# Layer 2's attention weights built transposed, as the larger of two separable products

### What is the reference?

```python
def _L2_gnn_ref(h, adj, W, a):
    Wh = jnp.einsum('bnd,de->bne', h, W)          # N = 1024 nodes, D = 128
    a_src, a_dst = (a[:D_out], a[D_out:])
    s_i = Wh @ a_src
    s_j = Wh @ a_dst
    e = jax.nn.leaky_relu(s_i[:, :, None] + s_j[:, None, :], negative_slope=ALPHA)   # ALPHA = 0.2
    e = jnp.where(adj == 0, -jnp.inf, e)
    attention = jax.nn.softmax(e, axis=-1)
    return jnp.einsum('bij,bjd->bid', attention, Wh)
...
h = jnp.maximum(_layernorm(x, axis=-1), 0.0)
x = x + _L0_gnn_ref(h, adj, ...)      # typed attention, softmax over j
h = jnp.maximum(_layernorm(x, axis=-1), 0.0)
x = x + _L1_gnn_ref(h, adj, L1_gnn_W, L1_gnn_B)      # mean over neighbours
h = jnp.maximum(_layernorm(x, axis=-1), 0.0)
x = x + _L2_gnn_ref(h, adj, L2_gnn_W, L2_gnn_a)
h = jnp.maximum(_layernorm(x, axis=-1), 0.0)
x = x + _L3_gnn_ref(h, adj, L3_gnn_A)      # attention, softmax over j
```

### Which lines change?

exp(leaky(s_i + s_j)) is the larger of exp(s_i) exp(s_j) and exp(0.2 s_i) exp(0.2 s_j). With a factor that belongs to the query alone left out (it cancels in the softmax), the weight of the pair is max(raised0[j] * factor[i], raised1[j]), times the adjacency. The new code builds it with j on the partitions and i along the row, so that it is already in the form in which TensorE takes it. For each half of the queries (hf, 512 of them) and each key tile j, ScalarE multiplies (lift), VectorE takes the larger and multiplies with the transposed adjacency codeT (weigh), and TensorE runs four float32 matmuls (gather) against whv, which has a column of ones for the denominator. codeT is written by eight DMA transposes of 256 KB each from the loaded adjacency, issued by SyncE as its tiles land. One shift from the largest s_i and s_j (peaks, spread, shifts) keeps the exponentials in range. The transposes of the weights on TensorE, the row maxima, the row exponentials, the copies out of PSUM and GpSimd's mask additions of layer 2 are gone, and so are the warm matmuls inside its loop; one warm of 6 stands ahead of layer 3. In layer 3 the last group to be normalised is tiles 6 and 7 instead of tile 7 alone. Matmuls of the projections change as the diff shows.

```diff
--- before.py
+++ after.py
...
+LARGEST_INVERSE = 1.0e20
+LIFTS = 4
+WEIGHED_ON_POOL = ()
...
-SHARED = {(0, 0, 4): 2, (0, 4, 8): 5, (2, 6, 8): 7}
+SHARED = {(0, 0, 4): 2, (0, 4, 8): 5, (2, 6, 8): 7, (3, 6, 8): 7}
...
-CENTRED = ((1, 7, 8), (2, 6, 8), (3, 7, 8))
+CENTRED = ((1, 7, 8), (2, 6, 8), (3, 6, 8))
...
+    if all_types:
+        order += attention_by_rows((s0, s1, s2), (t1, t2), (w0, w1, w2, w3))
+    else:
+        order += attention_by_columns((t1, t2), (w0, w1, w2, w3))
...
+def attention_by_columns(t, w):
+
+    w0, w1, w2, w3 = w
+    g0, g1, g2 = GROUPS[2]
+    c0, c1, c2 = [("columns", 2) + g + (0,) for g in GROUPS[2]]
+    r0, r1, r2 = [("rows", 2) + g + (0,) for g in GROUPS[2]]
+    order = [("fill",) + r0, ("fill",) + c0, ("empty",) + t[0], ("empty",) + t[1], ("fill",) + c1, ("fill",) + c2]
+    order += [("peaks",), ("fill",) + w0, ("spread",), ("fill",) + r1, ("fill",) + r2, ("shifts",)]
+    order += [("raised", 0), ("factor", 0), ("raised", 1), ("fill",) + w1, ("fill",) + w2, ("fill",) + w3]
+    lifts = [("lift", hf, j) for hf in range(2) for j in range(R) if (hf, j) not in WEIGHED_ON_POOL]
+    weighs = [("weigh", hf, j) for hf in range(2) for j in range(R)]
+    order += lifts[0:1] + weighs[0:1] + [("empty",) + w0, ("empty",) + w2]
+    order += lifts[1:2] + weighs[1:2] + [("empty",) + w1, ("empty",) + w3]
+    order += lifts[2:5] + [("factor", 1)] + lifts[5:] + weighs[2:]
+    order += [("gather", 0, 4, j) for j in range(R)] + [("take", 0, 2), ("take", 2, 4)]
+    g0, g1, g2 = GROUPS[3]
+    t0 = ("turn_h", 3) + g0 + (0,)
+    order += [("stats", 3) + g0, ("rstd", 3) + g0] + norm(3, *g0)
+    order += [("gather", 4, 6, j) for j in range(R)] + [("take", 4, 6), ("stats", 3) + g1, ("rstd", 3) + g1]
+    order += norm(3, *g1)
+    order += [("gather", 6, 8, j) for j in range(R)] + [("fill",) + t0, ("take", 6, 8)]
     return order
...
+        codeT = sb("codeT", [P, R, N], F16)
...
+        weighed_late = sb("weighed_late", [P, R, HALF], F32)
...
+        def weighed(hf, j):
+
+            return z[:, :, :].rearrange("p a (h n) -> p (a h) n", n=HALF)[:, j, :] if hf == 0 else weighed_late[:, j, :]
+
+        def lifted(n):
+            return probs[:, :, :].rearrange("p a (h n) -> p (a h) n", n=HALF)[:, n % LIFTS, :]
+
+        def gathered(t):
+
+            o = (t % 2) * (D + 1)
+            return banks[(TURNED + 1, SPARE, SCORES + 2, SCORES + 3)[t // 2]][:, o:o + D + 1]
+
+        columns = banks[TURNED][:, 0:2 * R].rearrange("p (r k) -> p k r", k=2)
+        spread = banks[SPARE][:, 0:2 * P].rearrange("p (k n) -> p k n", k=2)
...
+                        for r in range(R) if not all_types else ():
+                            sp.wait_ge(adj_in[r], 16)
+                            sp.dma_start_transpose(codeT[:, :, r * P:(r + 1) * P], code[:, r, :]
+                                                   ).then_inc(adj_turned[r], 16)
...
+                            elif kind == "columns":
+                                if not all_types:
+                                    pe.wait_ge(wb_step, 6)
+                                for j in range(b, e):
+                                    to, ns = head[:, 2 * j:2 * j + 2], slice(j * P, (j + 1) * P)
+                                    nc.tensor.matmul(to, hT_hi[:, ns], wr_hi[:, :, 0], start=j == 0, stop=False)
+                                    nc.tensor.matmul(to, hT_hi[:, ns], wr_lo[:, :, 0], start=False, stop=False)
+                                wait_emptied(pe, rows_of("turn_h", layer, b, e))
+                                for j in range(b, e):
+                                    to, ns = head[:, 2 * j:2 * j + 2], slice(j * P, (j + 1) * P)
+                                    mm = nc.tensor.matmul(to, hT_lo[:, ns], wr_hi[:, :, 0], start=False, stop=j == R - 1)
...
+                        elif ev[0] == "spread":
+                            pe.wait_ge(peak_done, 1)
+                            for c in range(2):
+                                mm = nc.tensor.matmul(spread[:, c, :], peak[:, c:c + 1].to_broadcast([P, P]),
+                                                      ident[:, :], start=c == 0, stop=c == 1)
+                            mm.then_inc(spread_done, 1)
+                        elif ev[0] == "gather":
+                            _, b, e, j = ev
+                            if b == 0:
+                                wait_emptied(pe, rows_of("wh", 2, j, j + 1))
+                            if j == 0:
+                                pe.wait_ge(const_set, 7)
+                                pe.wait_ge(factor_done, 1 + b // 4)
+                            wait_weighed(pe, b // 4, j)
+                            for t in range(b, e):
+                                o = (t % 4) * P
+                                mm = nc.tensor.matmul(gathered(t), weighed(b // 4, j)[:, o:o + P], whv[:, j, :],
+                                                      start=j == 0 and t % 2 == 0, stop=j == R - 1 and t % 2 == 1)
+                                if j == R - 1 and t % 2:
+                                    mm.then_inc(gather_done, 1)
...
+                        elif ev[0] == "raised":
+                            which = ev[1]
+                            act.wait_ge(shift_done, 3 if which else 1)
+                            nc.scalar.activation(raised[:, which, :], columns[:, 1, :], ACT.Exp,
+                                                 scale=0.2 if which else 1.0,
+                                                 bias=shift[:, 1 + which:2 + which]).then_inc(raised_done, 1)
+                        elif ev[0] == "factor":
+                            hf = ev[1]
+                            st = ("rows", 2) + (GROUPS[2][2] if hf else GROUPS[2][0]) + (0,)
+                            act.wait_ge(filled, steps.index(st) + 1)
+                            act.wait_ge(shift_done, 2)
+                            nc.scalar.activation(s_j[:, hf * HALF:(hf + 1) * HALF], banks[bank_of(st)], ACT.Exp,
+                                                 scale=0.8, bias=shift[:, 0:1]).then_inc(factor_done, 1)
+                        elif ev[0] == "lift":
+                            _, hf, j = ev
+                            n = lift_steps.index((hf, j))
+                            act.wait_ge(factor_done, hf + 1)
+                            act.wait_ge(raised_done, 1)
+                            if n >= LIFTS:
+                                wait_weighed(act, *lift_steps[n - LIFTS])
+                            nc.scalar.activation(lifted(n), s_j[:, hf * HALF:(hf + 1) * HALF], ACT.Identity,
+                                                 scale=raised[:, 0, j:j + 1]).then_inc(lift_done, 1)
...
+                        elif ev[0] == "peaks":
+                            dve.wait_ge(filled, steps.index(("columns", 2) + GROUPS[2][2] + (0,)) + 1)
+                            nc.vector.tensor_reduce(peak[:, :], columns, AX.X, ALU.max).then_inc(peak_done, 1)
+                        elif ev[0] == "shifts":
+                            dve.wait_ge(spread_done, 1)
+                            settled(nc.vector.tensor_reduce(peak_all[:, :], spread, AX.X, ALU.max))
+                            nc.vector.tensor_scalar(shift[:, 1:2], peak_all[:, 1:2], -1.0, None, ALU.mult
+                                                    ).then_inc(shift_done, 1)
+                            dve.wait_ge(shift_done, 1)
+                            nc.vector.tensor_scalar(shift[:, 0:1], peak_all[:, 0:1], shift[:, 1:2], -0.8,
+                                                    ALU.max, ALU.mult).then_inc(shift_done, 1)
+                            dve.wait_ge(shift_done, 2)
+                            nc.vector.tensor_tensor(shift[:, 2:3], shift[:, 0:1], shift[:, 1:2], ALU.add
+                                                    ).then_inc(shift_done, 1)
+                        elif ev[0] == "weigh" and ev[1:] not in WEIGHED_ON_POOL:
+                            _, hf, j = ev
+                            n = lift_steps.index((hf, j))
+                            for r in range(R) if (hf, j) == (0, 0) else ():
+                                dve.wait_ge(adj_turned[r], 16)
+                            dve.wait_ge(raised_done, 2)
+                            dve.wait_ge(lift_done, n + 1)
+                            nc.vector.scalar_tensor_tensor(weighed(hf, j), lifted(n), raised[:, 1, j:j + 1],
+                                                           codeT[:, j, hf * HALF:(hf + 1) * HALF], ALU.max, ALU.mult
+                                                           ).then_inc(weighed_dve, 1)
+                        elif ev[0] == "take":
+                            _, b, e = ev
+                            dve.wait_ge(gather_done, b // 2 + 1)
+                            for t in range(b, e):
+                                ins = nc.vector.reciprocal(den_inv[:, t:t + 1], gathered(t)[:, D:D + 1])
+                            settled(ins)
```

(55 more changed lines are left out.)

116 lines of the change are left out of this document (74 added, 42 removed).

### What does the profiler show before the change?

One profiled execution on the slowest core, in us unless ns is written; L12 is line 12 of the kernel. 1 busy time (PEld: TensorE's weight loads), 2 busy tenths in 40 slices (PEclk: granted clock), 3 DMA queues, 4 the chain that ended last, 5 costly groups with the idle time before them and its releaser, 6 DMA issues.

```text
span 150.8 us, 3512 instructions; the slowest of 8 cores (147.4 to 150.8 us)
## 1 busy us (share of the span) xinstructions
PE 133.8 (89%) x1257; PEld 109.2 (72%) x1259; DVE 118.7 (79%) x360; ACT 111.2 (74%) x211; POOL 67.8 (45%) x83
## 2 busy tenths in 40 slices
PE   5949999899997989989988959999999789999690
PEld 5937457474873769969977939999994468777680
DVE  0735899898889999865998998999767689888860
ACT  3126488978876767899776999999576997887820
POOL 1579035799300003470653799920558075652000
PEclk9986999999999999999999999999999999999999
DMA  4874997000000000000000000000000000002011
GB/s 126 143 164 51 166 141 138 0 0 7 0 0 0 0 4 0 4 4 0 4 0 0 4 0 0 2 0 7 0 0 4 0 0 0 4 0 70 2 50 32
DMA packets 3748, 4.26 MB, mean 28 GB/s; under 512 B 272, under 2 KB 2448, under 8 KB 3728
## 3 DMA queue, kind: packets, MB, share of 16 engines
q0 software_dynamic: 1152, 2.10, 9.1%
q1 hardware_dynamic: 2576, 1.90, 5.2%
HBM read 5.57 MB, written 0.52 MB: 40 GB/s over the span
## 4 chain that ended last, share of the span: by engine, by line
PE 64%; DVE 12%; ACT 9%; issue 6%; DMA 5%; SPq 1%; POOL 0%; ACTq 0%; DVEq 0%
PE turned L833 10%; PE out_ps L871 8%; DMA w_early<-in_early 5%; PE scores L462 4%; PE scores L464 4%; PE scores L463 4%; PE out_ps L462 3%; PE out_ps L464 3%; PE out_ps L463 3%; ACT probs L1034 3%; DVE scores L1257 2%; PE scores L817 1%; PE scores L813 1%; PE scores L814 1%; PE turned L670 1%
## 5 line engine op out<-in xcount | busy, mean ns | idle before, releaser
L833 PE MATMUL turned<-ident,probs 128*128 128x128 f32 x192 | 25.4, 275 | 4.5 <-ACT probs L1034 3.4
L1034 ACT ACTIVATE probs<-z,exp_bias 128x1024 f32<-128x1024 f32 x24 | 27.6, 1151 | 0.0
L833 PEld LDWEIGHTS turned<-ident,probs 128*128 128x128 f32 x192 | 21.2, 141 | 7.4 <-ACT probs L1034 6.3
L511 POOL TENSOR_TENSOR rstd<-var_eps,minus_half 128x4 f32<-128x4 f32 (+2 forms) x13 | 10.4, 797 | 34.6 <-DVE minus_mean L1140 34.5
L1362 DVE TENSOR_TENSOR pT<-turned,pT 128x512 f16<-128x512 f32 x32 | 20.5, 683 | 3.7 <-ACT pT L1050 3.6
L1050 ACT ACTIVATE pT<-turned 128x512 f16<-128x512 f32 x32 | 17.4, 597 | 3.9 <-PE turned L833 3.9
L462 PE MATMUL out_ps<-val_hi,pT 128*128 128x128 f16 x112 | 19.5, 219 | 0.5 <-DVE xs L1376 0.5
L464 PE MATMUL out_ps<-val_hi,pT 128*128 128x128 f16 x112 | 19.5, 219 | 0.0
L463 PE MATMUL out_ps<-val_lo,pT 128*128 128x128 f16 x112 | 19.5, 219 | 0.0
L576 POOL TENSOR_TENSOR z<-s_j,minus 128x1024 f32<-128x1024 f32 x7 | 15.2, 2210 | 3.2 <-ACT s_j L976 3.2
L985 ACT ACTIVATE probs<-scores 128x512 f32<-128x512 f32 x16 | 9.6, 598 | 8.0 <-DVE scores L1257 8.0
(11 more groups left out here) (264 smaller groups left out, 338.1 us busy)
## 6 DMA issues: line engine op xcount, KB each, us to landing
code<-in_adj POOLq DMA_DIRECT2D x8, 256.0 KB, 9.2
xs<-in_x SPq DMA_DIRECT2D x2, 256.0 KB, 4.1
w_later<-in_later SPq DMA_DIRECT2D x1, 384.0 KB, 8.4
w_early<-in_early SPq DMA_DIRECT2D x1, 256.0 KB, 8.0
out_x<-xs SPq DMA_DIRECT2D x1, 256.0 KB, 2.3
w_early<-in_early SPq DMA_DIRECT2D x1, 195.5 KB, 8.0
out_x<-xs SPq DMA_DIRECT2D x1, 128.0 KB, 3.6
out_x<-xs SPq DMA_DIRECT2D x2, 64.0 KB, 2.4
```

Of the source, the lines that this page charges most:

```text
L833: mm = nc.tensor.transpose(turned[:, hf, j * P:(j + 1) * P], probs[:, g % 2, c * P:(c + 1) * P], ident[:, :])
L1034: nc.scalar.activation(probs[:, g % 2, :], z[:, g % Z, :], ACT.Exp, bias=exp_bias[:, g % 2:g % 2 + 1], accum_out=row_sum[:, g % 4:g % 4 + ...
```

### What were the times without the change?

| what | value |
|---|---|
| time, median of 3 runs (lowest to highest) | 151.08 us (150.82 to 151.26) |
| profiled execution, span of the slowest core (core 0) | 150.8 us |
| spans of the 8 cores | 147.4 to 150.8 us |
| granted TensorE clock, mean of each core | 0.987 to 1.000 |
| busy over the span: TensorE, VectorE, ScalarE, GpSimd | 133.8, 118.7, 111.2, 67.8 us |
| adjacency loads, 8 of 256 KB, median from issue to landing | 9.2 us |

### Faster or slower?

Faster: a run takes 3.4% less time than it did.

The changed kernel takes 145.94 us (median; 145.28 to 146.44), against 151.17 us for the kernel before. The ratio is 0.9655 with a 95% interval of 0.9615 to 0.9694: 5.2 us, or 4.6 to 5.8 us, are gained. The profiled execution of the changed kernel has a span of 144.6 us on its slowest core (core 6); the eight spans run from 142.5 to 144.6 us.

The account below looks back on a forecast made before the run. The prediction took TensorE to set the end of old layer 2 and VectorE to bound the new one. It summed 151.1 - 5.0 + 0.6 = 146.7 us, range 144.8 to 149.5 us.

Parts of the forecast that it names:

- TensorE sets the end of the old layer 2: Layer 2, old kernel: TensorE runs from 81.57 to 110.63 us, eight tiles 21.3 us; removing transposes saves it 7.0 us.
- 64 matmuls at 0.224 us, 14.3 us, stay: Layer 2 on TensorE: the matmuls are kept, 14.3 us, the last one near 102.3 us, ahead of VectorE's end.
- The start takes 4.7 us: Head of layer 2: serial chain of columns, peaks, spread, shifts, factor, lift; first weigh 4.7 us after 81.57, at 86.3 us.
- The bound moves to VectorE: Layer 2: weighs end at 98.2 us, additions and statistics at 106.9 us, turning at 108.3 instead of 113.29, gaining 5.0 us.
- 0.6 us are given back to a lower clock: TensorE idling ahead of the first gather and layer 3, without warm matmuls, lowers the clock and slows first scores: 0.6 us.
- The rival, late DMA transposes: Adjacency transposes run serially at 10.5 us each, last lands at 97 us, time 157 us; chance of a slower kernel 0.12.
- Layers 0, 1 and 3 unchanged: Outside layer 2: otherwise no change in time, as the codes should be transposed long before 86 us.

### Why was the prediction right in its result, and where it missed?

**The main cause.** TensorE is freed of 64 transposes, 7.0 us, in a form in which the other engines are light enough to let it use most of that time: the time fell from 151.17 to 145.94 us. With 64 transposes of the same size put back into the changed kernel, reading nothing of the weights and awaited by nobody, it took 150.16 us against 150.92 us of the old kernel, and the stage from layer 0's last query projection to layer 3's last turning was 74.3 us, as in the old kernel, instead of 69.3 to 69.7 us. Taking transposes away alone did not do it: the old kernel with 42 of its 64 left out, with two output banks and a clock that held (1.00 from 84 to 112 us on seven of eight cores), took 148.86 us, 2.4 us less than the old kernel beside it, and only 1.1 us of that gain lay in the stage. There ScalarE went on at 2.65 us a tile, beside TensorE's 2.66 us of before. The new form gives ScalarE sixteen lifts at about 0.64 us, 10.3 us, instead of eight tiles at 2.65 us, 21.2 us. It was the two together that made 5.2 us. VectorE (3.3 to 3.7 of 4 us busy in that kernel's loop) and GpSimd (2.17 us a tile) stood close behind, and the new form lightens them too; how much of the gain needs that, no run separates.

**TensorE sets the end of the old layer 2, with 0.87 us of transposes and 1.79 us of matmuls a tile: right but not whole.** ScalarE was busy for the whole of the stretch from 94 to 98 us too, at 2.65 us a tile. The prediction never counted what ScalarE had per tile in the old kernel, and did not need to, because the change lightened it as well. A reader who only took the transposes away on the strength of this argument would have expected 4.6 us from those 42 and got 2.4 us, of which 1.1 us in the layer. A second thing was hidden: the transposes stood in the time in which VectorE emptied the only output bank. With 48 of them left out, matmuls and addition took turns at 2.56 us a tile and the clock fell to its 1.2 GHz level (granted 0.50 from 88 to 92 us); that kernel took 150.04 us, and its stage was no shorter than before.

**64 matmuls at 0.224 us, 14.3 us, stay: right.** The first matmul against the weights (gather) starts at 86.27 us and the last ends near 101.2 us on the slowest core, 15.0 us; 102.3 us had been forecast. Counted from layer 0's last query projection, the last matmul of layer 2 ends 63.1 us after it instead of 71.5 us, 8.4 us earlier. Only 4.7 us of this arrive, because layer 3's last turning follows it by 6.4 us instead of 2.7 us.

**The start takes 4.7 us: right.** From the first projection at 80.54 us to VectorE's first pass over the weights (weigh) at 85.38 us it is 4.84 us.

**The bound moves to VectorE, which reaches the last statistics 20.6 us after the first weigh and the turning 1.4 us later: this is the step that failed, in two terms that cancelled.** That VectorE comes next was right. Measured on the slowest core, the variance of tiles 6 and 7 is there at 103.70 us, 18.3 us after the first weigh: the sixteen weighs with the copies between took 11.5 us instead of 11.9 us, and additions and statistics 6.8 us instead of 8.7 us. These had been taken from the mean duration of single instructions and rounded up for the waits, where successive ones overlap. ScalarE's sixteen multiplications (lifts) took 10.3 us where 9.6 us had been counted, which cost nothing, since VectorE held them. VectorE in the changed kernel, core 6:

```profile
102.08 0.61 DVE L1528 SCALAR_TENSOR_TENSOR xs<-scores,den_inv,xs 128x128 f32<-128x128 f32 x2
102.73 0.49 DVE L1313 BATCH_NORM_STATS2 stats<-xs 128x6 f32<-128x128 f32 x2
...
103.53 0.17 DVE L1318 TENSOR_SCALAR var_eps<-mean_var 128x2 f32<-128x2 f32 x1
...
105.96 0.74 DVE L1360 SCALAR_TENSOR_TENSOR src_lo<-out_ps,w_early,src_hi 128x512 f16<-128x512 f32 x1
...
106.95 0.50 DVE L1337 TENSOR_SCALAR hn<-hn,rstd 128x128 f32<-128x128 f32 x1
```

Two additions take 0.61 us where 0.70 had been counted. Then, from 103.70 to the turning at 107.59 us, it is 3.9 us instead of 1.4 us. The factor of tile 7 is there at 104.5 us, but its scaling (L1337) stands behind the low parts of the first group, which wait for that group's own chain. With the scaling moved ahead, the kernel took 144.56 us, and the turning came 1.5 us earlier on five cores. And VectorE is not alone: with fourteen of the sixteen weighs cut to half their columns, 2.8 us less of its busy time, the stage shrank by 0.8 us, and VectorE waited for the lifts.

**0.6 us are given back to a lower clock, for TensorE's idle time ahead of the first gather and ahead of layer 3: it does not show in this kernel.** The clock does fall on some cores. Ahead of layer 3, here on core 6 (length, busy us of PE, PEld, DVE, ACT and POOL, granted clock, DMA share, GB/s):

```profile
101.30:107.60 6.30, 3.87 (x19) 3.48 (x19) 4.84 (x21) 4.16 (x10) 4.46 (x9) 0.73 0.00 0
107.60:112.00 4.40, 4.40 (x22) 2.13 (x23) 2.64 (x8) 2.81 (x6) 1.05 (x2) 1.00 0.00 0
```

and on core 1 it is 1.00 in the stretch from 99.8 to 106.1 us. Yet both need 69.6 us for the stage, since VectorE's order held the turning anyway, and the clock is back before the scores. At the first gathers it falls too, on cores 0 and 2; core 0 of the changed kernel, and core 7 of the kernel before at the start of its loop:

```profile
86.00:90.00 4.00, 4.00 (x22) 4.00 (x22) 3.93 (x7) 4.00 (x8) 0.00 (x0) 0.57 0.00 0
```

```profile
88.00:90.00 2.00, 2.00 (x12) 2.00 (x11) 1.71 (x3) 2.00 (x4) 2.00 (x1) 0.50 0.00 0
```

In the changed kernel this costs nothing: the stage is 69.3 and 69.4 us on cores 0 and 2. In the kernel before the stage was 75.8 us instead of 74.3 us on that core: the matmuls of the first tile in the loop took 2.96 us at the lower clock, against 1.95 us on core 0. So the new form also loses less to the clock; how much of the 5.2 us this is, no run separates. Once the order on VectorE was mended, the stage was about 1 us longer on the three cores where the warm matmuls ran at the lower clock (68.9 to 69.1 us against 67.8 to 68.1 us).

**The rival, late DMA transposes: did not happen.** On the slowest core they land 3.6 us after issue in the median and 16.6 us after it at the most; the last is issued at 33.0 us, and they are needed at 85 us. Added to the old kernel alone they left it at 150.62 us. The Trainium skill, Advanced Engine Details and Errata, X-Bar Transpose (TRN2), has transposing DMAs as fast as regular ones; the trace does not speak against it, with a median of 3.6 us from issue to landing for 256 KB transposed and 9.2 us for 256 KB loaded, though the loads were queued seven at a time.

**Layers 0, 1 and 3 unchanged: right.** From the last turning to the end it is 36.9 us on core 1, before and after.

Forecast 146.7 us, measured 145.94 us. VectorE's stretch was counted 2.3 us too long and the head of layer 3 2.5 us too short; that the two cancelled was luck, and the sum shows only the rest.

### What carries over to other kernels?

When an engine is 100% busy in a stretch, look for a second one that is too, before you price what its relief is worth: taking work off one of two level engines bought 2.4 us here for 4.6 us, and 1.1 us of it in the layer itself. Work that looks like pure cost may fill a hand-over (a single accumulator bank) or hold the clock, so test its removal with these taken out. After a stage gets shorter, walk the in-order queue of each engine at the seam: an instruction whose operand is ready may stand behind one that waits.

### What did the runs show of the hardware?

A float32 transpose of 128x128 on TensorE costs 0.109 us in a dense row (0.87 us for eight), half of the 0.224 us of a float32 matmul of the same shape. Eight DMA transposes of 256 KB in float16, from SBUF to SBUF beside layer 0, cost nothing measurable (150.62 us against 150.92 us), although each holds the issuing queue for about 1.3 us in the median and one held it for 7.9 us. With 48 transposes left out, TensorE's clock fell to 0.50 after a stretch in which it was busy for 1.98 of 4 us. In one execution of the kernel with the scaling moved it fell behind the gathers on three cores of eight (0.50 to 0.67 from 103 to 106 us), whose six warm matmuls took 2.7 to 2.8 us, while the other five ran them at full clock in 1.5 to 1.6 us. On three of these five (cores 3, 5 and 7) the clock had already fallen at the first gathers (0.68 to 0.77 from 84 to 88 us); their gathers ended later, TensorE's wait behind them was 0.7 instead of 2.0 us, and their stage was 68.1 us, against 67.8 us on the two cores with no fall.
